# Layer 0 of a two-layer graph attention kernel: one exponential instruction over 2048 columns for each of pairs 2 to 13

## The diff under test

For pairs 2 to 13 the two exponential instructions of a pair, 1024 columns each, become one instruction over the two neighbouring slots, 2048 columns. It waits until both clips of the pair are done, and signals 2 when it ends. Pairs 0 and 1, and 14 and 15, keep two instructions. The data, the slots and the order of the instructions on each engine stay.

```diff
+            def exp0_pair(p):
+                act.wait_ge(l0_clipped, 2 * p + 2)
+                if 2 * p >= RING0:
+                    act.wait_ge(l0_mixed, p - 3)
+                to, of = 2 * p % RING0, 2 * p % STAGE
+                act.activation(ring[:, to:to + 2, :], stage[:, of:of + 2, :], ACT.Exp, scale=EXP_SCALE0).then_inc(l0_exped, 2)
+
...
             for p in range(PAIRS):
                 log_sums(p)
                 inverse_sums(p)
-                for u in (2 * p + 4, 2 * p + 5):
-                    if u < UNITS:
-                        exp0(u)
+                if p + 2 < PAIRS - 2:
+                    exp0_pair(p + 2)
+                elif p + 2 < PAIRS:
+                    exp0(2 * p + 4)
+                    exp0(2 * p + 5)
                 if p in (9, 12):
                     deviation((p - 9) // 3)
```

## What the kernel has to compute

```python
# layer 0; B=8, N=1024, F=128, H=4 heads of 32, chunks of 128 keys
scores = jnp.einsum('bhnd,bhjcd->bhnjc', q, kc) / jnp.sqrt(Dh)
scores = jnp.clip(scores, -10.0, 10.0)
scores = jnp.where(mask == 0, -10.0, scores)
attn = jax.nn.softmax(scores, axis=-1)              # over the 128 keys of a chunk
ctx = jnp.einsum('bhnjc,bhjcd->bhnd', attn, vc)
out = ctx @ Wo.T + bo + x
out = (out - mu) * jax.lax.rsqrt(var + EPS) * gamma + beta
# then x = layernorm(x + out), layer 1 (mask -inf, softmax over all 1024 keys), layernorm(x + out1)
```

## Where the time went without the edit

| what | value |
|---|---|
| time, median of 3 runs | 156.35 us (156.3 to 156.55) |
| the profiled execution's own time | 156.62 us |
| its span on the slowest core (all cores 153.3 to 154.8) | 154.8 us |
| TensorE busy | 145.1 us, 94% |
| VectorE busy | 131.7 us, 85% |
| ScalarE busy | 120.0 us, 78% |
| unit exponentials of layer 0, all 32 | 32.4 us busy, mean 1046 ns, first at 10.3 us, last at 63.7 us |

### Its profile

The page is one execution under the profiler, slowest core; times in us unless marked ns, Lnnn a source line. Parts: engine busy times, 40 slices in busy tenths (PEclk is TensorE's granted clock), DMA queues, the critical chain, the costliest instruction groups (busy, mean ns, idle before and its releaser), DMA issues. The chain is left out here.

```text
span 154.8 us, 4193 instructions; the slowest of 8 cores (153.3 to 154.8 us)
## 1 busy us (share of the span) xinstructions
PE 145.1 (94%) x1690; PEld 84.9 (55%) x1690; DVE 131.7 (85%) x252; ACT 120.0 (78%) x204; POOL 38.2 (25%) x43
## 2 busy tenths in 40 slices
PE   6999999999998897999879999999999999999990
PEld 2644222232353444777444557766766668767980
DVE  0176699999999999877868998989899989999764
ACT  3258799999988999944629998888888985888922
POOL 5140004577390895630200000000011000141100
PEclk9999999999999999999999999999999999999998
DMA  4939965559993000000000000000000000002002
GB/s 146 154 46 134 157 108 137 206 57 130 139 169 61 0 4 0 4 4 0 0 0 2 0 4 0 0 6 0 4 0 4 0 0 4 2 4 70 4 0 68
DMA packets 5747, 7.08 MB, mean 46 GB/s; under 512 B 224, under 2 KB 4320, under 8 KB 5728
## 3 DMA queue, kind: packets, MB, share of 16 engines
q0 software_dynamic: 3168, 4.19, 20.4%
q1 hardware_dynamic: 2560, 2.63, 5.3%
HBM read 10.49 MB, written 0.52 MB: 71 GB/s over the span
## 5 line engine op out<-in xcount | busy, mean ns | idle before, releaser
L698 DVE CUSTOM_DVE_ANT_0 stage<-bank,bias_mask 128x1024 f32<-128x1024 f32 x32 | 37.9, 1221 | 5.2 <-issue 4.1
L876 ACT ACTIVATE stage<-stage,row_max 128x1024 f32<-128x1024 f32 x32 | 36.3, 1140 | 2.7 <-DVE row_max L698 2.7
L855 ACT ACTIVATE ring<-stage 128x1024 f32<-128x1024 f32 x32 | 32.4, 1046 | 2.4 <-DVE stage L611 1.9
L401 PEld LDWEIGHTS bank<-ident,stage 128*128 128x128 f32 x256 | 27.5, 140 | 11.7 <-ACT stage L876 9.7
L401 PE MATMUL bank<-ident,stage 128*128 128x128 f32 x256 | 32.9, 278 | 0.5 <-DVE y L635 0.2
L886 ACT ACTIVATE ring<-bank 128x512 f32<-128x512 f32 x32 | 19.1, 597 | 8.6 <-PE bank L401 8.6
L611 DVE SCALAR_TENSOR_TENSOR stage<-bank,clip_mask 128x1024 f32<-128x1024 f32 x16 | 18.8, 1218 | 2.9 <-issue 1.6
L708 DVE COPY ring<-bank 128x512 f32<-128x512 f32 x32 | 20.6, 684 | 0.2 <-PE bank L401 0.2
L986 POOL TENSOR_TENSOR ctx_t<-ctx_t,scaled 128x512 f32<-128x512 f32 x10 | 12.8, 1281 | 26.3 <-DVE scaled L628 26.3
L382 PE MATMUL bank<-k1x_t,q1x_t 32*128 32x512 f32 x64 | 18.0, 639 | 1.3 <-ACT k1y_t L834 0.8
L299 PE MATMUL bank<-q_t,k_t 32*128 32x128 f32 (+2 forms) x256 | 18.4, 401 | 0.7 <-DVE stage L611 0.3
(11 more groups left out here) (91 smaller groups left out, 161.2 us busy)
## 6 DMA issues: line engine op xcount, KB each, us to landing
bias_mask<-adj POOLq DMA_DIRECT2D x1, 2048.0 KB, 18.1
clip_mask<-adj_t POOLq DMA_DIRECT2D x1, 1024.0 KB, 13.5
c_in<-pack_c SPq DMA_DIRECT2D x1, 768.0 KB, 7.4
clip_mask<-adj_t POOLq DMA_DIRECT2D x1, 512.0 KB, 8.2
x_tok<-x SPq DMA_DIRECT2D x1, 512.0 KB, 6.0
a_in<-pack_a SPq DMA_DIRECT2D x1, 387.0 KB, 3.1
b_in<-pack_b SPq DMA_DIRECT2D x1, 384.0 KB, 6.5
clip_mask<-adj_t POOLq DMA_DIRECT2D x2, 128.0 KB, 6.6
```

Source lines behind the costliest of these rows:

```text
L401: mm = pe.transpose(bank_of(name)[:, t * P:(t + 1) * P], stage[:, u % STAGE, (HT * c + t) * P:(HT * c + t + 1) * P], ident[:, :])
L698: dve.tensor_tensor_reduce(out=stage[:, u % STAGE, :], in0=bank[:, 2 * (u % 2):2 * (u % 2) + 2, :].rearrange("p h n -> p (h n)"), in1=bias ...
L855: act.activation(ring[:, u % RING0, :], stage[:, u % STAGE, :], ACT.Exp, scale=EXP_SCALE0).then_inc(l0_exped, 1)
L876: act.activation(stage[:, u % STAGE, :], stage[:, u % STAGE, :], ACT.Exp, bias=row_max[:, u:u + 1], scale=-1.0, accum_out=row_sum[:, u:u + ...
```

## Measured

New time over old: 1.0023, so close to no change.

The changed kernel takes 156.74 us (median of 20 runs) against 156.37 us for the kernel before (20 runs). The ratio is 1.0023, with a 95% interval of 1.0015 to 1.0031: it is slower by about 0.23%.

What follows compares the result with a forecast made beforehand. VectorE, busy all the time from 30 to 40 us, was taken to set the pace. Sum: 156.35 - 0.1 (layer 0 start-up) + 0.1 (loop in steps without masks) = about 156.35 us, range 155.9 to 156.9 us.

Steps and rivals of the forecast that it cites:

- VectorE sets the pace: From 30 to 40 us, where the change acts, VectorE is busy all the time and ScalarE for 9.90 of 10 us.
- ScalarE's saved time is worth next to nothing: Twelve merged exponentials save 12 x 0.13 = 1.6 us of ScalarE time, almost none of it on the path.
- the prediction's allowance for the start of the layer: Where layer 0 starts up, 0.1 us of ScalarE's saving was allowed as a gain.
- a loop of two steps closes: Scale to clips' end 2.95, signal 0.05, exponential 1.77, logarithm 0.60, reciprocal 0.63, signal 0.10: 6.10 us, before 5.28.
- it costs only 0.1 us: In the few steps without masks (5.7 us for two) the loop does not fit; 0.1 us lost was allowed.
- ScalarE's own step of 3.04 us: In the few steps without masks, ScalarE's step (31.55 to 34.59) was said to set the same pace already.
- the later steps have room: Two steps of VectorE with masks take 6.58 us, so the loop of 6.10 us fits there.
- the `stage` slots freed later cost nothing: The slots come free later, but well over a microsecond before the clip that wants them.
- The way to a slower time: Long instruction as slow as two, loop 6.23 us, VectorE waiting from 20 to 32 us: 156.75 us; slower by over 0.2%: 0.21.

## Looking back

### Why the prediction of no change was wrong

**The main cause.** A merged exponential starts only after the second clip of its pair (a clip is VectorE's instruction that fills one of its slots), and behind it on ScalarE stands the reciprocal that VectorE's next scale waits for (the instruction that multiplies a pair's context with its reciprocals). In one step, that of the exponential of pair 5, this chain had almost no room: ScalarE used to begin it 0.27 us before the second clip ended, and the reciprocal was done only 0.12 us before the scale of pair 4 began, 0.09 us of which the signal takes. With the merged instruction ScalarE began 0.35 us later, the reciprocal ended 0.28 us later, and the scale of pair 4 began 0.25 us later, which VectorE never made up. Merging pair 5 alone moved the time from the first scale to the end from 133.62 to 133.88 us (+0.26); merging all twelve pairs gave 133.87 (+0.25); two plain instructions with the same late start for pairs 2 to 13 gave 133.94 (+0.32). The whole program's time rose from 156.37 to 156.74 us, by 0.15 to 0.31%.

**That VectorE sets the pace and ScalarE's saved time is worth next to nothing: right.** The merged instruction takes 0.10 us less from start to start (1.80 against 1.90 us; the prediction had 0.13). ScalarE's busy time from 30 to 40 us fell from 9.90 to 9.28 us, but that is the 0.62 us that it now waits for clips there (0.17 and 0.45), and no measure of the saving. Only the first merged pair gave something to the end: merging pair 2 alone brought the end forward by 0.10 us, as the prediction's allowance for the start of the layer had it. With all pairs merged this gain was gone again by the scale of pair 2 (6.23 us after the first scale, against 6.15 with pair 2 merged alone and 6.24 before). Merging pairs 7 to 13 gave 0.00. The Trainium skill (Perfetto Trace Analysis, Optimizing Scalar/DVE Operations) puts the data-access overhead of an instruction of ScalarE on SBUF at about 93 ns and says that grouping can improve throughput if the engine is saturated. The 0.10 us agrees with the first. On the second, ScalarE was 99% busy in this stretch and grouping still lost time: VectorE beside it was busy for 10.00 of 10 us, and the grouped instruction starts later. The same section says that, where ScalarE isn't saturated but causes idle time on another engine, breaking instructions up may let work be completed sooner. In the changed kernel ScalarE was busy for 9.28 of 10 us, and with two instructions in place of each merged one, each started after its own clip, the time from the first scale to the end fell from 133.87 to 133.61 us.

**That a loop of two steps closes: right, and the loop was 0.1 us too short.** The prediction named the loop scale, clips, exponential, logarithm, reciprocal, scale, and made it 6.10 us. In the changed kernel it measures 6.18 us from VectorE's scale of pair 2 to that of pair 4 (2.95 to the clips' end, 0.08 to the exponential, 1.82 to the logarithm, 0.61, 0.63, 0.09) and 6.23 us from pair 0 to pair 2. The signal was taken as 0.05 us, which no row showed, and measures 0.08; the exponential was taken as 1.77 and measures 1.82.

**That it costs only 0.1 us, made up by as large a gain: this is the step that failed.** The prediction argued that in the steps without much mask work ScalarE's own step of 3.04 us set the same pace already, so that its loop of 6.10 us was only 0.02 us longer than two such steps (6.08). It read how early ScalarE used to start from one step, the exponential of pair 6, which began 0.10 us before its second clip ended. That step is the harmless one: merging pair 6 alone left 133.62 us. One step earlier the overlap was 0.27 us.

The pace of ScalarE was read rightly, and in these early steps VectorE's is about the same: in the kernel before, the exponentials of pairs 2 to 9 begin 3.03 to 3.04 us apart, and the scale of pair 4 comes 12.17 us after the first, where four such steps make 12.16. What the pace hides is that VectorE, with a mask of 0.42 us to make, was late at the scale of pair 2 (6.24 us instead of 6.08) and made it up by the scale of pair 4, which came 5.93 us later. The loop takes 6.18 us at the least there, so this can't be made up any more: 6.23 + 6.18 is 12.41 us, and 12.42 was measured. The cost of the late start was 0.34 us between the scales of pairs 1 and 5 (from 12.65 to 12.99 us), not 0.1.

**That the later steps have room: right.** From pair 7 on, two steps of VectorE with masks, or with the statistics of the layer norm, take 6.41 us or more, longer than the loop, and merging pairs 7 to 13 cost nothing, though in the changed kernel ScalarE waits for the clips in front of four of them too, for up to 1.41 us. The overlap that was lost there was larger than at pair 5, 0.90 us at pair 9, but the reciprocal behind it had 1.08 us to spare.

**That the `stage` slots freed later cost nothing: right.** With one signal for both exponentials but each started after its own clip, the kernel kept its 133.61 us and a ratio of 1.0003 (0.9991 to 1.0014).

**The way to a slower time was named with the wrong cause.** The prediction had 156.75 us if the long instruction took as long as two. The instruction did save its 0.10 us; that 156.74 us was measured is luck, as the time came near it by another road. Of the difference of the times, 0.37 us, the traces account for 0.25; the rest is within the measurement's interval and stays open.

### What to carry to other kernels

Merging two instructions makes the first half wait for the second half's data; look up, for every merged instance and not for one, how far ahead of the last producer's end the engine used to start, and how much time what stands behind it in the same queue has to spare. The overhead saved here was 0.10 us; at pair 5 the start came 0.35 us later with 0.03 us to spare, and that one instance out of twelve made the loss, while at pair 9 an overlap of 0.90 us was lost for nothing. In this kernel merging paid only where all inputs were ready well before the engine came to them (pair 2, whose clips had ended 0.8 us earlier; the end came 0.10 us sooner). Compare traces from a common event: the scatter between cores and runs was larger than the effect, while the distances within the program repeated to a few hundredths of a microsecond.

### What the runs showed of the hardware

- A merged exponential that waits starts 0.08 to 0.09 us after the clip's end; a plain one of 1024 columns that waits starts 0.03 us after it (28.85 to 28.88 us in the kernel with two plain instructions that both wait for the second clip). When neither has to wait, both start 0.54 us after the start of the reciprocal in front of them. The cause of the 0.05 us was not tried.
- 1024 columns more cost the exponential 0.87 us (a median of 1.911 us for 2048 columns against 1.042 us for 1024). The Trainium skill (VectorE: DVE Perf Modes, The TRN2 errata) has a fixed 224 cycles and one cycle for each column at 1.2 GHz for ScalarE between SBUF tiles, which by estimate makes 1.89 and 1.04 us; the traces agree with both within 0.02 us.
